# A fused two-layer conditioned kernel: order of work in its last loop

**Profiler page.** How to read it: one execution, slowest core, us unless ns; L and a number is a source line. 1 busy time by engine, 2 the same in 40 slices (tenths; PEclk the granted TensorE clock), 3 DMA queues, 4 the chain that set the end, 5 groups by cost and what they waited for, 6 DMA issues and landing times.

```text
span 1062.9 us, 17633 instructions
## 1 busy us (share of the span) xinstructions
PE 910.1 (86%) x5022; PEld 777.6 (73%) x5023; DVE 480.5 (45%) x1351; ACT 351.8 (33%) x927; POOL 440.5 (41%) x392
## 2 busy tenths in 40 slices
PE   5878888877896799999979999999887578688887
PEld 5778888865675677777757777777677577577776
DVE  6733345345565433233213233232378855444555
ACT  3344444331221233333323433433343122123321
POOL 4523244459684440449699930000077722000011
PEclk9989899868998899999989999999898669899999
DMA  6667698877895546548667434334389875545551
GB/s 160 168 174 180 194 284 256 262 241 242 275 323 151 139 101 176 158 102 238 184 179 224 143 107 110 99 115 128 105 239 304 276 220 141 138 125 145 139 149 68
DMA packets 125921, 190.39 MB, mean 179 GB/s; under 512 B 19760, under 2 KB 68912, under 8 KB 125488
## 3 DMA queue, kind: packets, MB, share of 16 engines
q1 hardware_dynamic: 78672, 85.27, 30.7%
q0 software_dynamic: 21216, 70.57, 22.0%
q10 hardware_dynamic: 25984, 33.96, 9.1%
HBM read 108.92 MB, written 59.83 MB: 159 GB/s over the span
## 4 chain that ended last, share of the span: by engine, by line
PE 54%; DVE 9%; DMA 5%; SPq 5%; POOL 3%; issue 2%; ACT 2%; ACTq 1%; DVEq 0%; POOLq 0%
PE bank L712 45%; SPq L402 4%; PE bank L1207 4%; DMA xrow<-x_rows 3%; DVE csum L1765 2%; PE bank L1225 2%; POOL pack L1927 1%; PE bank L722 1%; DVE A L661 1%; PE bank L832 1%; DMA gath<-tile_y,yslot 1%; POOL gath L2037 1%; DMA x_rows<-csum 1%; DMA csum<-token_y 1%; POOL pack L1924 1%
## 5 line engine op out<-in xcount | busy, mean ns | idle before, releaser
L712 PE MATMUL bank<-pack,xT 128*128 (+1 forms) x1344 | 374.5, 420 | 38.2 <-DVE yo L1833 18.1
L712 PEld LDWEIGHTS bank<-pack,xT 128*128 128x128 f32 x1344 | 249.6, 197 | 87.6 <-DVE yo L1833 18.9
L712 PE MATMUL bank<-pack,zT 128*128 (+1 forms) x576 | 155.8, 407 | 21.4 <-DVE zT L1698 21.4
L712 PE MATMUL bank<-xin,composite 128*128 128x256 f32 x960 | 137.8, 307 | 15.0 <-DMA composite<-kernels 14.8
L712 PEld LDWEIGHTS bank<-pack,zT 128*128 128x128 f32 x576 | 107.5, 192 | 54.1 <-DVE zT L1698 22.7
L1693 DVE TENSOR_TENSOR xT<-bank,xT 128x512 fp32r<-128x512 f32 x96 | 66.2, 691 | 178.3 <-ACT xT L972 178.1
L712 PEld LDWEIGHTS bank<-xin,composite 128*128 128x128 f32 x960 | 133.0, 218 | 18.0 <-DMA composite<-kernels 17.1
L722 PE MATMUL bank<-A,back_taps 128*128 128x224 f32 (+2 forms) x720 | 113.3, 316 | 27.4 <-DVE A L661 22.7
L722 PEld LDWEIGHTS bank<-A,back_taps 128*128 128x128 f32 x720 | 105.8, 209 | 31.0 <-DVE A L661 25.7
L1927 POOL TENSOR_TENSOR pack<-rawp,pack 128x1552 fp32r<-128x1552 f32 (+1 forms) x28 | 91.9, 3284 | 3.1
L1977 POOL DMA_INDIRECT sorted_x<-prow,slot x64 | 62.7, 980 | 72.0 <-DVE slot L1536 47.8
(11 more groups left out here) (295 smaller groups left out, 1129.3 us busy)
## 6 DMA issues: line engine op xcount, KB each, us to landing
tin<-sorted_x SPq DMA_DIRECT2D x80, 256.0 KB, 3.1
tile_y<-ty ACTq DMA_DIRECT2D x80, 256.0 KB, 3.6
rawp<-in_packs POOLq DMA_DIRECT2D x53, 256.0 KB, 5.4
rawp<-in_packs POOLq DMA_DIRECT2D x12, 528.0 KB, 7.3
composite<-kernels SPq DMA_DIRECT2D x72, 80.0 KB
raw<-in_packs POOLq DMA_DIRECT2D x20, 256.0 KB, 5.8
composite<-kernels1a SPq DMA_DIRECT2D x64, 80.0 KB, 2.8
composite<-kernels1b SPq DMA_DIRECT2D x64, 80.0 KB, 2.1
```

The lines of the kernel that those rows point to most:

```text
L712: mm = pe.matmul(dst, lhs(p), rhs(q), start=start and k == 0, stop=stop and k == n - 1)
```

**Old kernel.**

| what | value |
|---|---|
| median of 3 runs | 1068.74 us (1064.27 to 1069.59) |
| profiled execution, its own time | 1064.72 us |
| its span in the profile | 1062.9 us |
| TensorE busy (matmul) | 910.1 us, 86% |
| VectorE busy | 480.5 us, 45% |
| ScalarE busy | 351.8 us, 33% |
| GpSimd busy | 440.5 us, 41% |
| mean granted clock of TensorE | 0.924 of full |

**Reference program.**

```python
def _L1_cond_ref(x, style, weights, biases, mod_w, mod_b):
    out = x
    for i, typ in enumerate(('same', 'upsample', 'same', 'downsample')):
        out = _layer(out, style, weights[i], biases[i], mod_w[i], mod_b[i], typ)
    return out

def _L0_ffn_ref(hidden_states, ...):
    ...
    out = jnp.einsum('eti,ehi->th', zw, Wd)       # zw is zero but for 4 experts of each token
    out = out + jax.nn.silu(x @ Sg.T) * (x @ Su.T) @ Sd.T
    return out.reshape(orig_shape)

def _L1_ffn_ref(x, W_base, b_base, W_gate, A, B):
    result = jnp.einsum('bnd,od->bno', x, W_base) + b_base
    logits = jnp.einsum('bnd,ed->bne', x, W_gate)
    probs = jax.nn.softmax(logits.astype(jnp.float32), axis=-1)
    top_p, top_i = jax.lax.top_k(probs, TOP_K)
    top_p = top_p / jnp.sum(top_p, axis=-1, keepdims=True)
    route_w = jnp.sum(jax.nn.one_hot(top_i, E, dtype=x.dtype) * top_p[..., None], axis=-2)
    h = jnp.einsum('bnd,erd->bner', x, A)
    hw = h * route_w[..., None]
    delta = jnp.einsum('bner,eor->bno', hw, B)
    return result + delta * SCALING

x = x + _L0_ffn_ref(_L0_cond_ref(x, ...), ...)
x = x + _L1_ffn_ref(_L1_cond_ref(x, ...), ...)
```

**Patch.** It has five parts. (1) The rows of x are loaded two pairs ahead: pairs 0 and 1 before the last loop, pair i + 2 at the end of SyncE's iteration i. (2) The odd groups' kernels are placed by GpSimd's queue instead of SyncE's, in GpSimd's order behind the gathers and bias additions of the iteration. (3) On VectorE `result` stands ahead of the next `x_low`, which now comes after `likeliest`; on ScalarE `exponents` stands ahead of `x_high`. (4) On TensorE the two groups' base products are parted by the second `apply`, and the four stages of the ends' sums stand farther apart. (5) Each building step sums one group, 9 in all instead of 14; the other seven sums (two before) go into the first four iterations of the last loop.

```diff
--- before.py
+++ after.py
@@ -363,10 +363,9 @@
 
         NB = NG // 2
         CREDIT = 2
-        BUILD_SUMS = {-1: (0,), 0: (1,), 1: (2,), 2: (3,), 3: (4, 5), 4: (6, 7), 5: (8, 9), 6: (10, 11), 7: (12, 13)}
-        EARLY_SUMS = 14
+        EARLY_SUMS = 9
         ENDS = {1: 2, 3: 3, 5: 4}
-        SUMS = {0: (14,), 1: (15,)}
+        SUMS = {0: (9, 10), 1: (11, 12), 2: (13, 14), 3: (15,)}
 
         PARTS = ((0, 0), (0, 1), (1, 0))
 
@@ -531,11 +530,11 @@
                 summed(g)
                 if g < 2:
                     load_x1(g)
-                    place_kernel(sp, 1, g)
+                if g == 0:
+                    place_kernel(sp, 1, 0)
+            for g in range(2, 4):
+                load_x1(g)
             for i in range(NB + 2):
-                for u in range(2):
-                    if 2 * i + 2 + u < NG:
-                        load_x1(2 * i + 2 + u)
                 if i + 1 < NB:
                     place_kernel(sp, 1, 2 * i + 2)
                 for u in range(2):
@@ -546,8 +545,9 @@
                         store_out(2 * i - 4 + u)
                 for g in SUMS.get(i, ()):
                     summed(g)
-                if i + 1 < NB:
-                    place_kernel(sp, 1, 2 * i + 3)
+                for u in range(2):
+                    if 2 * i + 4 + u < NG:
+                        load_x1(2 * i + 4 + u)
             for u in range(2):
                 sp.wait_ge(s_out[u], 16 * (NB + 1))
 
@@ -758,7 +758,7 @@
             products_into(pe, [(bank[4 + u][:, (2 - k) * C:(2 - k + K1) * C], lambda p, k=k: bt[c][:, p, k, :],
                                 lambda q: A1[:, q, u, :]) for k in range(TAPS)]).then_inc(s_p0, 1)
 
-        def apply(pe, c, g, between=None):
+        def apply(pe, c, g):
             u = g % 2
             pe.wait_ge(s_placed[c][u], 128 * (g // 2 + 1))
             pe.wait_ge(s_xl[c], g + 1)
@@ -769,8 +769,6 @@
                               [(lambda p, d=d: kernel0[:, u, pair, d, :, :].rearrange("k b n -> k (b n)")[:, p::2],
                                 lambda q, d=d: xin[:, u, q, pair, 2 * REACH - d:2 * REACH - d + PH])
                                for d in range(STEPS5)])
-                if between and pair == 0:
-                    between()
             mm.then_inc(s_conv[c], 1)
 
         def turn_rows(pe, c, g):
@@ -1071,10 +1069,10 @@
                         xt_high_of(act, 1, 2 * i - 2 + u)
                 if i < NB:
                     conv_rows(act, 1, 2 * i)
+                if i > 0:
+                    exponents(i - 1)
                 if i + 1 < NB:
                     x_high(act, 1, 2 * i + 2)
-                if i > 0:
-                    exponents(i - 1)
                 if i < NB:
                     conv_rows(act, 1, 2 * i + 1)
                 if i + 1 < NB:
@@ -1340,17 +1338,21 @@
                     for u in range(2):
                         low_products(2 * i - 4 + u)
                 if i > 0:
+                    if i in ENDS:
+                        pe.wait_ge(s_xtl[1], 2 * i)
+                        ends_sums(pe, ENDS[i], 0)
                     low_rank(i - 1)
                     if i in ENDS:
-                        ends_sums(pe, ENDS[i], 0)
+                        ends_sums(pe, ENDS[i], 1)
                     base_products(2 * i - 2)
-                    if i in ENDS:
-                        ends_sums(pe, ENDS[i], 1)
-                    base_products(2 * i - 1)
                     if i in ENDS:
                         ends_sums(pe, ENDS[i], 2)
                 if i < NB:
-                    apply(pe, 1, 2 * i + 1, (lambda: ends_sums(pe, ENDS[i], 3)) if i in ENDS else None)
+                    apply(pe, 1, 2 * i + 1)
+                if i in ENDS:
+                    ends_sums(pe, ENDS[i], 3)
+                if i > 0:
+                    base_products(2 * i - 1)
                 if i > 0:
                     turn_low(i - 1)
             for u in range(2):
@@ -1847,19 +1849,19 @@
                 if k >= 0:
                     for u in range(2):
                         a0_low(dve, 1, 2 * k + u)
-                for g in BUILD_SUMS.get(k, ()):
-                    combine(g)
+                if k == NB - 1:
+                    ends_evict(dve, link, 1, 3)
+                if k >= -1:
+                    combine(k + 1)
                 if k in (4, 5):
                     x_low(dve, 1, k - 4)
-                if k > 3:
+                if 3 < k < NB - 1:
                     ends_evict(dve, link, 1, k - 4)
             for i in range(NB + 2):
                 if 0 < i <= NB:
                     largest, likeliest, weigh, rank_low, _ = late1(i - 1)
                     for u in range(2):
                         xt_low_of(dve, 1, 2 * i - 2 + u)
-                if i + 1 < NB:
-                    x_low(dve, 1, 2 * i + 2)
                 if i > 1:
                     for u in range(2):
                         late1(i - 2)[4](u)
@@ -1870,13 +1872,18 @@
                     if i in ENDS:
                         ends_evict(dve, link, ENDS[i], 1)
                     likeliest()
-                    if i in ENDS:
-                        ends_evict(dve, link, ENDS[i], 2)
+                if i + 1 < NB:
+                    x_low(dve, 1, 2 * i + 2)
+                if i in ENDS:
+                    ends_evict(dve, link, ENDS[i], 2)
+                if 0 < i <= NB:
                     weigh()
-                if i in ENDS:
+                for n, g in enumerate(SUMS.get(i, ())):
+                    combine(g)
+                    if n == 0 and i in ENDS:
+                        ends_evict(dve, link, ENDS[i], 3)
+                if i in ENDS and i not in SUMS:
                     ends_evict(dve, link, ENDS[i], 3)
-                for g in SUMS.get(i, ()):
-                    combine(g)
                 if 0 < i <= NB:
                     for u in range(2):
                         rank_low(u)
@@ -2038,13 +2045,19 @@
                                             in_offset=bass.IndirectOffsetOnAxis(ap=yslot[:, g, k:k + 1], axis=0))\
                         .then_inc(s_gat[u], 16)
 
-            for g in range(NG - 1):
+            for g in range(EARLY_SUMS + 2):
                 gather(g)
-            for g in range(2):
-                add_bias(g)
-            gather(NG - 1)
-            for g in range(2, NG):
-                add_bias(g)
+                if g == 3:
+                    place_kernel(pool, 1, 1)
+            for i in range(NB + 1):
+                for g in SUMS.get(i, ()):
+                    if g + 2 < NG:
+                        gather(g + 2)
+                if i > 0:
+                    for u in range(2):
+                        add_bias(2 * i - 2 + u)
+                if 2 * i + 3 < NG:
+                    place_kernel(pool, 1, 2 * i + 3)
 
 
 # ---- launch: one core; numpy lays the inputs out
```

**After the run.** Change in run time: -3.0%.

The changed kernel takes 1034.38 us (median; 1030.11 to 1038.4) against 1066.8 us for the kernel before, run beside it. The ratio is 0.9695, with a 95% interval of 0.9644 to 0.9746. The profiled execution took 1030.11 us, its span is 1028.2 us. Now and then an execution is over 1.5% longer than the fastest of its kernel: ratios leave such a slow one out and medians hold it, here only one of 1048.34 us, of the kernel before with the order on VectorE and ScalarE alone.

The account below looks back on a forecast made before the run. VectorE's sums were taken to hold TensorE back at the building stage's end, and late rows of x in the loop. Terms of 12, 7 and 18 us sum to 37 us off 1068.7, about 1032 us, range 1016 to 1053 us.

Parts of the forecast that it names:

- In the loop TensorE waits for the rows of x: Last loop: rows of x load behind eight kernel transfers; of TensorE's 28 us idle there, 18 us would go.
- Five sums leave the building stage: End of building stage, where VectorE holds TensorE back: five sums of 3.1 us each leave, 12 of about 15 us won.
- the sums moved into the loop fit: Last loop: VectorE is busy 78 of 160 us, so seven sums, about 22 us less two already there, fit.
- TensorE, less idle, should keep a higher clock: From 851 to 875 us: 18 us busy at 0.66 would be near 13 at 0.93, less idle too; 7 us.
- The way to the other side: Loop: GpSimd places kernels 3, 5, 7 behind gathers awaiting sums, some 10 us each; about 1079 us; slower had chance 0.07.

**Why the prediction was right, and where its mechanism was not.**

The time was right: 1032 us, 1016 to 1053 us and faster were forecast, and 1034.38 us was measured, a ratio of 0.9695 (0.9644 to 0.9746). The sum was 12 us for the sums that leave the building stage, 7 us for a higher clock at the loop's start and 18 us for waits in the loop, 37 us in all. The two profiles give 15.7 us, a loss of 3.1 us and 22.1 us, 34.7 us in all. That the total came out so near is partly luck: the 10 us that were missed at the loop's start were for the most part made up by what the other two terms gave beyond the forecast.

**Main cause.** The gain in the loop comes from the order of work on VectorE and ScalarE: in each iteration `result` and the choice of experts now stand ahead of `x_low`, the step that waits for the next pair's rows. With that order alone, in the kernel before, the last loop (from the first apply to the end) took 186.8 us instead of 212.0, 25.2 us less, and the kernel 1035.64 us (ratio 0.9701, 0.962 to 0.9783). By the whole time that is as much as the whole change; but 6.7 us more of its profile's gain lie ahead of the loop, where nothing had been edited, and are not the order's. With the order undone in the changed kernel the time was 1042.79 us (0.9811, 0.9766 to 0.9856), the one part whose loss is clear of the changed kernel's interval; the loop then took 206.8 us. So the other four parts together still gain 1.9%, most of it ahead of the loop, and the gains of the parts do not add up. How much of the order is `result` depends on the measure: moved alone, it took 20.6 of the 25.2 us off the loop, but its ratio was 0.9838 (0.9787 to 0.9889), about half of the gain in time; 4.6 us between those two profiles lie ahead of the loop. The rest is the choice of experts with ScalarE's exponents, and how these two divide it wasn't tried.

**"In the loop TensorE waits for the rows of x" (18 us).** The size was near, but not for what it counted: the 18 us were idle time of TensorE, and of the 22.1 us won from the third apply (the first of the second pair) to the end 14.5 are idle time. The other 7.6 us are the clock, of which more below. The reason was half right. The prediction held the late load of x, behind the eight transfers of a kernel, to be a part of the cost, and saw in its removal the gain. With the odd kernels' transfers put back ahead of the loads, and all else as changed, the time was 1033.55 us (0.9716, 0.9677 to 0.9755), no loss that can be measured. Late rows cost mainly through what stands behind them in VectorE's order: before, VectorE stood idle 8.59 us for a row and then did two results in 1.28 us, for which TensorE had been waiting; with `result` moved ahead, and the load as late as before, the row came at 909.95 us and the base products had begun at 903.54 us. The Trainium skill ("TensorE: Matmul & The Clock Gate", on the engine queue depths under its architectural detail) calls ScalarE's and VectorE's queues strict FIFO; this trace agrees, since `result`, whose inputs were there, waited those 8.59 us behind `x_low`.

**The clock in the loop.** A part of the gain that the prediction did not count there is the clock. In the kernel before the 24 base products behind a wait of 8.43 us took 8.17 us. The granted clock had fallen to 0.50, the lower of its two levels (1.2 GHz), while TensorE stood idle; it was still 0.50 from 913.25 to 918.25 us, and 1.00, the upper level (2.4 GHz), from 919.25 us on, 0.68 in the mean. With `result` ahead and so without the wait the same products took 5.80 us at 1.00. Over the whole loop, with the order alone, TensorE's busy time fell by 8.0 us and its idle time by 17.0 us. The Trainium skill ("TensorE: Matmul & The Clock Gate", "What's actually happening") has the clock at 1.2 or 2.4 GHz by TensorE's recent activity, with nothing between; this trace agrees, since the mean of 0.68 is a stretch at 0.50 and one at 1.00.

**"Five sums leave the building stage" (12 us).** The first apply comes 15.7 us earlier in the two profiles, and 18.2 us earlier than in the changed kernel with the sums put back. What failed is the step "the sums moved into the loop fit", which went by VectorE's busy time alone: with the sums in it the loop takes 192.9 us, without them 181.9 us, so 11.0 of 18.2 us are paid back; the waits of TensorE for kernels placed late come to 13.0 us with them and 4.1 us without. By the ratios (0.9744 with the sums put back, 0.9695 with them moved) 5 us remain, and the intervals overlap, so even that isn't established.

**"TensorE, less idle, should keep a higher clock" at the loop's start (7 us).** This failed, since TensorE was not less idle there. From the first apply to the third the changed kernel takes 20.9 us at a mean clock of 0.66, the kernel before 17.9 us at 0.69. What holds it is a slow load: the rows of a group, whose load took 3.4 to 5.4 us in the kernel before, took 9.85 us from 842 us on, and ScalarE's `x_high` for it stands ahead of the second group's eviction, so that TensorE stood idle for 8.97 us. The earlier start isn't the reason: with the sums put back, and the loop as late as before, TensorE waited 10.18 us at the same place. Nor is it the order on VectorE and ScalarE, with which alone that wait was 3.68 us. What makes the load slow stays open.

**The way to the other side.** The prediction feared that GpSimd would place three kernels late, behind gathers that wait for the sums, at some 10 us each. That came true in two iterations: TensorE waited 5.75 and 6.80 us. Which engine's queue it is makes no difference that was measured: with the odd kernels on SyncE behind the loads the waits stayed (6.49 us the longest, 14.1 us in all) and the time was 1029.39 us (0.9664, 0.9612 to 0.9717), not told apart from the change; ahead of the loads they came to 4.8 us in all. On either engine the placement stands behind the sums of its iteration; as the last figure shows, what else stands between the two counts as well.

**TensorE's order**, which the prediction did not price by itself, was worth 6.5 us by the profiles (the loop took 199.4 us with the old order, 192.9 us with the new); by the times (ratio 0.9768, 0.971 to 0.9826) it isn't resolved.

**What to carry to other kernels.**

Where an engine works in order, look not at how late an input is but at what stands behind the step that waits for it, and put ahead whatever another engine is waiting for. What a part is worth depends on what else is changed: here the order on VectorE and ScalarE gained 3.0% alone, and undoing it beside the other parts lost 1.2%. So do one part alone as well as undo one part; the moved sums alone were not tried here. Work moved into a stage where an engine is half idle still costs if waits of other engines hang on its place in the order there.

**What the runs showed of the hardware.**

A wait of TensorE cost more than its length: 24 matmuls after an idle time of 8.43 us took 8.17 us instead of 5.80, with a mean granted clock of 0.68 instead of 1.00 (0.50 when they began, 1.00 when they ended). The load of 128 rows of x, 3.9 us as a median in the loop of the kernel before, took 9.85 us in a stretch in which the DMA engines' busy share was 1.00, but 5.42 us in one in which it was 0.96, so that the share alone does not tell how slow a load will be. The eight transfers of a kernel took GpSimd's queue 4.5 to 4.7 us to issue, SyncE's 5.1 to 6.8 us.
